# Attention with sixteen heads: the fourth projection tile moved up beside the third, into the bank of the head outputs

**Trace summary.** One profiled execution on the slowest core, in us unless ns is written; L12 is line 12 of the kernel. 1 busy time (PEld: TensorE's weight loads), 2 busy tenths in 40 slices (PEclk: granted clock), 3 DMA queues, 4 the chain that ended last, 5 costly groups with the idle time before them and its releaser, 6 DMA issues. The chain is left out here.

```text
span 1069.3 us, 19960 instructions
## 1 busy us (share of the span) xinstructions
PE 974.0 (91%) x6486; PEld 683.8 (64%) x6486; DVE 766.4 (72%) x2235; ACT 692.3 (65%) x1738; POOL 709.0 (66%) x614
## 2 busy tenths in 40 slices
PE   2869999999999999999999999999999958898880
PEld 2546676667666766676666667666765628888880
DVE  4658878887888788879878977888688425344335
ACT  4548868876878588867877886878687304333423
POOL 4757766777778778786887787778677232444461
PEclk9789999999999999999999999999999978999995
DMA  4950000000001001000010010000000112433427
GB/s 150 321 155 21 26 26 16 29 26 29 26 24 36 18 28 34 26 28 24 26 32 23 26 35 29 26 24 26 29 25 25 41 39 61 120 102 113 122 63 246
DMA packets 62234, 60.86 MB, mean 57 GB/s; under 512 B 11143, under 2 KB 46254, under 8 KB 61888
## 3 DMA queue, kind: packets, MB, share of 16 engines
q1 hardware_dynamic: 57536, 52.12, 15.6%
q0 software_dynamic: 4608, 7.62, 2.2%
HBM read 40.26 MB, written 21.31 MB: 58 GB/s over the span
## 5 line engine op out<-in xcount | busy, mean ns | idle before, releaser
L620 DVE CUSTOM_DVE_ANT_0 bank_s<-bank_s,hidden 128x128 f32<-128x128 f32 (+3 forms) x512 | 239.4, 509 | 94.2 <-PE bank_s L880 93.7
L741 ACT ACTIVATE prob<-bank_s,negm 128x128 f32<-128x128 f32 (+3 forms) x512 | 263.3, 523 | 10.1 <-DVE negm L620 10.1
L451 POOL TENSOR_TENSOR swp<-sc,sinw 128x512 f32<-128x512 f32 x128 | 162.1, 1288 | 108.4 <-DVE sc L693 108.4
L880 PE MATMUL bank_s<-qkT 64*128 64x128 f32 (+3 forms) x1024 | 209.0, 485 | 0.0
L430 POOL TENSOR_TENSOR rot<-rot,swp 128x512 f32<-128x512 f32 x128 | 172.1, 1365 | 45.6 <-DVE rot L655 44.2
L921 PE MATMUL bank_t<-ident,prob 128*128 128x128 f32 x1280 | 189.8, 279 | 5.0 <-DVE probT L599 4.0
L444 POOL TENSOR_TENSOR rstd<-ssv,half 128x16 f32<-128x16 f32 x64 | 186.8, 2919 | 5.0
L764 ACT ACTIVATE raw<-bank_m 128x384 f32<-128x384 f32 x248 | 121.4, 490 | 98.5 <-PE bank_m L902 98.4
L921 PEld LDWEIGHTS bank_t<-ident,prob 128*128 128x128 f32 x1280 | 143.1, 141 | 35.8 <-DVE probT L599 20.5
L942 PE MATMUL bank_o<-probT,raw 128*64 128x512 f32 (+3 forms) x1024 | 154.1, 444 | 7.7 <-DVE outT L609 7.2
L1152 POOL DMA_INDIRECT results<-ye,goal x80 | 77.8, 972 | 91.9 <-DVE ye L1230 74.4
(11 more groups left out here) (130 smaller groups left out, 1601.7 us busy)
## 6 DMA issues: line engine op xcount, KB each, us to landing
invT<-inverse SPq DMA_DIRECT2D x128, 128.0 KB, 2.8
w<-in_w SPq DMA_DIRECT2D x32, 256.0 KB, 3.0
packed<-empty SPq DMA_DIRECT2D x10, 516.0 KB, 5.9
xe<-packed SPq DMA_DIRECT2D x16, 322.5 KB, 4.1
results<-empty SPq DMA_DIRECT2D x8, 512.0 KB, 6.6
inverse<-rinvT SPq DMA_DIRECT2D x256, 1.0 KB
rows<-results SPq DMA_DIRECT2D x16, 256.0 KB, 4.9
x<-in_x SPq DMA_DIRECT2D x8, 256.0 KB, 2.8
```

The costliest lines, as they stand in the source:

```text
L451: last = g.tensor_tensor(out=dst[:, :, :, lo:lo + D // 2], in0=src[:, :, :, hi:hi + D // 2], in1=tab[:, :, None, lo:lo + D // 2].to_broadc ...
L620: v.tensor_tensor_reduce(out=bank_s[:, q % 2, h, 0:(q + 1) * P], in0=bank_s[:, q % 2, h, 0:(q + 1) * P], in1=hidden[:, T - (q + 1) * P:T], ...
L741: return a.activation(prob_tile(h, q), bank_s[:, q % 2, h, 0:(q + 1) * P], ACT.Exp, scale=-1.0, bias=negm[:, q, h:h + 1], accum_out=psums[ ...
L880: last = t.matmul(bank_s[:, q % 2, h, 0:keys], qkT[D * h:D * h + D, par, 0, q * P:keys], qkT[D * h:D * h + D, par, 1, 0:keys], start=True, ...
```

**Starting point.**

| what | value |
| --- | --- |
| time, median of 3 runs | 1070.25 us (1069.34 to 1071.69) |
| time of the profiled execution | 1071.07 us |
| its span | 1069.3 us |
| PE (TensorE matmul) busy | 974.0 us, 91% |
| PEld (weight load) busy | 683.8 us, 64% |
| DVE (VectorE) busy | 766.4 us, 72% |
| ACT (ScalarE) busy | 692.3 us, 65% |
| POOL (GpSimd) busy | 709.0 us, 66% |

**Task.**

```python
qkv = jnp.einsum('btc,oc->bto', x, wqkv)          # x: 8 x 512 x 128
q, k, v = jnp.split(qkv, 3, axis=-1)
q = _rope(_rmsnorm(to_heads(q), q_norm_w), cos, sin)
k = _rope(_rmsnorm(to_heads(k), k_norm_w), cos, sin)
attn = jnp.einsum('bhtd,bhsd->bhts', q, k) * scale
attn = jnp.where(causal, attn, -jnp.inf)
attn = jax.nn.softmax(attn, axis=-1)
out = jnp.einsum('bhts,bhsd->bhtd', attn, v)
return jnp.einsum('bte,ce->btc', out.transpose(0, 2, 1, 3).reshape(B, T, H * D), wo)
```

**Modification.** In steps 0 and later, TensorE's list has project(3) right behind project(2), ahead of transposed(1) and of the extra work of stages 0, 2 and 3; it writes bank_o rather than bank_m, after `attended` of unit n-2 has read it. The extra work in bank_o and `values` now wait for ScalarE's copy of project(3). VectorE runs `attended` ahead of the copy `probs_out(0)` and no longer behind it. ScalarE copies project(3) ahead of the transposed probabilities in bank_t and no longer behind them.

```diff
-def projection_bank(n, i, bank_s, bank_m):
-
-    return bank_s[:, i // 2, i % 2, 0:QKV] if n < 0 else bank_m[:, 0:QKV]
+def projection_bank(n, i, bank_s, bank_m, bank_o):
+
+    if n < 0:
+        return bank_s[:, i // 2, i % 2, 0:QKV]
+    return bank_o[:, 0:QKV] if i == 3 else bank_m[:, 0:QKV]
...
                     peaks(0)
                     if n < UNITS:
+                        attended(step, -2)
                         probs_out(step, 0)
...
                     if n == UNITS:
                         turn_inverse()
                         probs_out(step, 0)
-                    attended(step, -2)
+                        attended(step, -2)
...
                     projected(2)
+                    projected(3)
                     if has_tile(step, 1, LAG):
 
                         wait(act, s_pt, n * 4)
                         a.activation(probT[:, :, :, 3 * P:T], bank_t[:, :, :].rearrange("p h (j k) -> p h j k", k=P),
                                      ACT.Copy).then_inc(s_probA, 1)
-                    projected(3)
...
-                        else:
+                        elif i < 3:
                             wait(pe, s_raw, n * 4 + (8 + i))
-                        bank = projection_bank(n, i, bank_s, bank_m)
+                        elif has_unit(step, -2):
+                            wait(pe, s_outT, n - 1)
+                        bank = projection_bank(n, i, bank_s, bank_m, bank_o)
...
                         wait(pe, s_probA, n * 2)
                         wait(pe, s_probT, n * 2)
+                        if has_unit(step, 2):
+                            wait(pe, s_raw, n * 4 + 12)
...
                     project(2)
+                    if n >= 0:
+                        project(3)
                     transposed(1)
+                    if has_unit(step, 2) and (step.at(0) or step.at(2) or step.at(3)):
+                        wait(pe, s_raw, n * 4 + 12)
                     if step.at(0):
...
-                    project(3)
+                    if n < 0:
+                        project(3)
```

More of the change, by code:

```diff
@@ L763, in projected @@
                             wait(act, s_proj, n * 4 + (i + 9))
-                            a.activation(raw[:, step.slot(2), i, :], projection_bank(n, i, bank_s, bank_m),
+                            a.activation(raw[:, step.slot(2), i, :], projection_bank(n, i, bank_s, bank_m, bank_o),
                                          ACT.Copy).then_inc(s_raw, 1)
```

**Predicted.** The prediction took the attention to be bound by TensorE's list, where waits add to the step. Its terms, 9 or 10 - 3 + 2, made some 8 us more: 1078 us, between 1064 and 1088.

**Effect.** The kernel now needs 1.5% more time.

The changed kernel takes 1086.37 us (median of 4 runs, 1086.35 to 1086.67) against 1069.8 us before (1069.24 to 1071.69): a ratio of 1.0152, 95% interval 1.0140 to 1.0164. It is slower by about 16.6 us. The span of the profiled execution grew from 1069.3 to 1084.6 us, by 15.3 us.

What follows compares the result with a forecast made beforehand.

Steps and rivals of the forecast that it cites:

- TensorE's list sets the step, and `values` will wait for ScalarE's copy: Attention, about 25 of 64 steps: later transposes delay ScalarE's copy of bank_t, so values waits 0.35 to 0.45 us, 9 to 11 us more.
- The projection holds the transposes up by 0.70 us: TensorE's list: project(3) ahead of the transposes takes 0.70 us; some 0.1 us may come back through a saved change of group.
- VectorE's new order holds nothing up: VectorE: output product ends near 431.6, before project(3) needs the bank; the copy near 432.5, before transposes at about 432.9.
- The steps that transpose normed tokens gain 0.2 us each, 3 us: In 14 steps, project(3)'s earlier copy removes a weight-load wait of about 0.7 us, 0.2 us counted real, some 3 us gained.
- The extra products of stages 0 and 3 reach VectorE up to 0.70 us later: In stages 0 and 3, extra products reach VectorE up to 0.70 us later, costing perhaps 2 us in all.
- The other side: Copy's delay vanishes in list slack; saved group changes give 0.1 us in 64 steps, about 1063 us; chance of faster 0.2.

**Why the prediction was right in its direction, and half as large as the outcome.**

The change costs 16.6 us (1069.8 to 1086.4), and its main cause is the place of the fourth projection on TensorE's list: whatever stands behind it comes later, and two things there are waited for. In plain steps, those without extra work, the product with the values (`values`) waits for ScalarE's copy of the transposed probabilities, some 8 us in all; in stage 3 VectorE waits for the counts, 3.8 us. With half of that copy left out of the changed kernel, plain steps fell from 11.70 to 11.32 us; with the old order put back in stages 0, 2 and 3 alone, stage 3 fell from 12.31 to 11.78 us; with both, the ratio to the kernel before went from 1.0152 to 1.0015 (1.0041 against the kernel before with the same half of the copy left out). The prediction was 1078 us, between 1064 and 1088, with 0.7 for slower. Times within a step are counted below from its second pair of score products.

- *TensorE's list sets the step, and `values` will wait for ScalarE's copy.* Right. The transposes start 0.52 us later in the step, the copy moves by as much, and `values` begins 0.10 us after its end instead of right behind `scores(2)`. The prediction put the delay at 0.35 to 0.45 us a step, in about 25 steps, 9 to 11 us. It is 0.34 us in most plain steps, 6.6 us in the 19 of stages 5 to 7, and 0.34 to 0.44 us in four more near the start and the end: some 8 us. That the size came so near is in part luck, as two misses nearly cancel: the shift was smaller than thought (next point), and the slack was not 0.25 but 0.15 us, since 0.10 us pass between the end of the copy and the start of `values`. 0.52 less 0.15 is the 0.37 us by which `values` starts later.
- *The projection holds the transposes up by 0.70 us, less some 0.1 us because two projections in one group save a change of group.* The second part was too small: 0.52 us in all, since the fourth projection follows the third at the pace of one matmul (438.44, then 438.62). TensorE as a whole gained nothing by it: from the start of the transposes to the start of the next group it is now 0.96 us, before 0.79, and `scores(2)` starts 2.76 us into the step, before 2.77.
- *VectorE's new order holds nothing up.* Right in plain steps: its copy ends at 438.94 and the transposes start at 439.14. Wrong in stages 1 and 4, where VectorE comes to the step later: there the output product, now ahead of the copy, moves the copy's end behind the end of the fourth projection (next point).
- *The steps that transpose normed tokens gain 0.2 us each, 3 us.* This failed. Stage 1 lost 0.18 us a step and stage 4 gained nothing: together 1.3 us more. In stage 1 the gain was real and eaten up: with the old order in stages 0, 2 and 3, which lets VectorE come in time, it took 0.19 us less than before the change. In stage 4 VectorE is as late as before the change, but its copy now stands behind the output product: it ended at 518.07, 2.04 us into the step and no longer 1.44, and the transposes could start only at 518.12. That the order costs the gain there is read from these times; no run put VectorE's order back alone.
- *The extra products of stages 0 and 3 reach VectorE up to 0.70 us later, some 2 us in all.* The mechanism was right and the size too small. Stage 3 alone cost 0.55 us in each of seven sequences, 3.8 us, because VectorE found no idle time afterwards to make up for it; stage 0 cost 0.7 us itself and, with VectorE's new order, the gain of stage 1. VectorE had less to spare than the 60 to 80% read off the page for the three other engines: before the change it was busy for 499 of the 600 us from 200 to 800 us, 83%.
- *Nothing was put down for step 2.* It cost 1.7 us. The fourth projection now writes the bank that VectorE's output product reads, and in this step that product waits 9.7 us for a transfer. Before, TensorE did the fourth projection, the transposes and `scores(2)` meanwhile; now they come after it.
- *The other side: the delay vanishes in slack that the modelled ends hide, 1063 us.* It did not happen; the wait appears as 18 times 0.32 us on TensorE between 200 and 800 us, where a plain step grew by 0.34 us.

The gain of the normed tokens and the loss of stages 0 and 3 were put at -3 + 2 us and came to +1.3 and +4.5 us: that is most of what is missing between 8 and 15.3 us of span. Step 2 added 1.7 us. The 1.3 us behind the last step stay open: this part took between 235.8 and 237.2 us in six profiles, also in kernels that do the same there.

**What to carry to other kernels.**

On an in-order engine that is the bottleneck, moving a group up moves down all that it passes, and the price is not the group's own time but what the passed work starts on other engines. So look, before moving, for the next wait on each piece that is passed (here 0.15 us of slack behind a copy of 1.02 us), and compare it with the length of the group. A group that moves into another bank also takes over the waits of that bank: here 1.7 us in the one step in which the bank's reader waits for a transfer. And price every kind of step by itself: where a second engine has no idle time left until the next meeting point, a delay of 0.55 us costs 0.55 us.

**What the runs showed of the hardware that was not expected.**

The wait of `values` for ScalarE's copy is booked as "issue" and not on ScalarE, so the list of waits alone would not have found it.

Step 2 depends on a transfer: VectorE's first output product waits for the inverse sums to come back from memory. Their transfers are issued behind the filling of two large tensors and the loading of the experts' first weights, the last of which is issued at 60.03 us in the kernel before, 0.78 us ahead of them. In the kernel before VectorE waits 8.8 us for them. In the changed kernel with half of ScalarE's copy left out it is:

```profile
DVE outT L611 <- DMA invT<-inverse: 12.3, 1, 12.3
```

It is 9.7 us in the changed kernel itself. The end of this product lies between 69.8 and 72.2 us in the six profiles, a scatter of some 2 us that goes into the whole time and that the change does not explain. What comes behind it does follow the change: from there to the second pair of score products of the next step it is 10.4 us in the two kernels without the change in this step, and 11.8 to 12.2 us in the four with it.
